# Four adjacency tiles rounded in one pass, and reciprocals turned one stage later

### What does this kernel compute?

```python
# three GCN layers, then residual and layer norm
h = relu(adj @ (x @ W1) + b1)
h = relu(adj @ (h @ W2) + b2)
x = layernorm(x + adj @ (h @ W3) + b3)
# attention with 8 heads of 32, the scores multiplied by a mask
q, k, v = x @ Wq.T + bq, x @ Wk.T + bk, x @ Wv.T + bv      # split into heads
s = (q @ k.T) * 32 ** -0.5 * (adj + adj)
ctx = softmax(s) @ v
out = layernorm(x + ctx @ Wo.T + bo)
```

### What was edited?

ScalarE rounds all four adjacency tiles in stage 6; before, it rounded three there and the fourth in stage 7. GpSimd's subtractions stay in their stages. In all iterations but the last, the transposes of a part's widened reciprocals move from directly behind its context to the next stage, behind the turns of that stage and ahead of its scores. The context now signals `pv_made` itself with its last matmul, and the transposes signal a semaphore of their own, `rinv_turned`, on which VectorE waits.

```diff
-FIRST_SPLITS, SPLITS = {4: (0, 1), 8: (2, 3)}, {6: (0, 1, 2), 7: (3,)}
+FIRST_SPLITS, HIGH, LOW = {4: (0, 1), 8: (2, 3)}, {6: (0, 1, 2, 3)}, {6: (0, 1, 2), 7: (3,)}
...
-        def splits_in(b, pair):
+        def splits_in(b, pair, table):
...
-            return (FIRST_SPLITS if b < 0 else SPLITS).get(pair, ())
+            return (FIRST_SPLITS if b < 0 else table).get(pair, ())
...
-                            pe.matmul(bank[DH * h:DH * (h + 1), k * P:(k + 1) * P], v_use[:, c, col:col + DH],
...
+                            last = pe.matmul(bank[DH * h:DH * (h + 1), k * P:(k + 1) * P], v_use[:, c, col:col + DH],
...
+                last.then_inc(pv_made, 1)
...
                     last = pe.transpose(context_bank(part)[:, n:n + P], rinv_wide[:, k, :], ident[:])
-                last.then_inc(pv_made, 1)
+                last.then_inc(rinv_turned, 1)
...
                     turn(b, first)
                     turn(b, second)
+
+                    if b != B - 1:
+                        turn_reciprocals(part_at(b, second, CTX_LAGS))
                     if (b, p) != STACK_LAST_AT:
                         scores(b, first)
                         scores(b, second)
                     if p not in CONTEXT_LAST:
                         context(joint)
-                        turn_reciprocals(joint)
+                        if b == B - 1:
+                            turn_reciprocals(joint)
...
                     if p in CONTEXT_LAST:
                         context(joint)
-                        turn_reciprocals(joint)
+                        if b == B - 1:
+                            turn_reciprocals(joint)
...
-                    for t in splits_in(b, p):          # ScalarE
+                    for t in splits_in(b, p, HIGH):
...
-                    dve.wait_ge(pv_made, part.n)       # widen_reciprocals
+                    dve.wait_ge(rinv_turned, part.n)
...
-                dve.wait_ge(pv_made, part.n + 1)       # copy_reciprocals
+                dve.wait_ge(rinv_turned, part.n + 1)
...
-                    if b >= 0 and SPLIT_IN_FRONT in splits_in(b, p):   # GpSimd
+                    if b >= 0 and SPLIT_IN_FRONT in splits_in(b, p, LOW):
...
-                    for t in splits_in(b, p):                          # GpSimd
+                    for t in splits_in(b, p, LOW):
```

More of the change, by code:

```diff
@@ L277, in gcn_attention_kernel @@
         copied_act, copied_dve = sem("copied_act"), sem("copied_dve")
-        rinv_raw, rinv_ready, pv_made, rinvT_ready, ctx_ready = (
-            sem("rinv_raw"), sem("rinv_ready"), sem("pv_made"), sem("rinvT_ready"), sem("ctx_ready"))
+        rinv_raw, rinv_ready, pv_made, rinv_turned, rinvT_ready, ctx_ready = (
+            sem("rinv_raw"), sem("rinv_ready"), sem("pv_made"), sem("rinv_turned"), sem("rinvT_ready"), sem("ctx_ready"))
         ctx_hi, ctx_split = sem("ctx_hi"), sem("ctx_split")
@@ L840, in context @@
                             turned_slot = probsT[:, turned_place(part.graph, GROUP * (part.first + k) + h), :]
-                            pe.matmul(bank[DH * h:DH * (h + 1), k * P:(k + 1) * P], v_use[:, c, col:col + DH],
-                                      turned_slot[:, c * P:(c + 1) * P],
-                                      start=(c == 0), stop=(c == NT - 1), tile_position=(0, DH * h))
+                            last = pe.matmul(bank[DH * h:DH * (h + 1), k * P:(k + 1) * P], v_use[:, c, col:col + DH],
+                                             turned_slot[:, c * P:(c + 1) * P],
+                                             start=(c == 0), stop=(c == NT - 1), tile_position=(0, DH * h))
+                last.then_inc(pv_made, 1)
             def turn_reciprocals(part):
```

### What does the profiler show before the change?

The page is one execution under the profiler, slowest core; times in us unless marked ns, Lnnn a source line. Parts: engine busy times, 40 slices in busy tenths (PEclk is TensorE's granted clock), DMA queues, the critical chain, the costliest instruction groups (busy, mean ns, idle before and its releaser), DMA issues.

```text
span 1121.4 us, 29965 instructions
## 1 busy us (share of the span) xinstructions
PE 1096.9 (98%) x10529; PEld 968.4 (86%) x10529; DVE 877.5 (78%) x2310; ACT 813.6 (73%) x1824; POOL 499.7 (45%) x1070
## 2 busy tenths in 40 slices
PE   8799999999999999999999999999999999999997
PEld 7688898988989888898988988888898988989875
DVE  3558787787878778787787878777887787877898
ACT  4257777777777877778777777776777777776785
POOL 3326264361734526254361734626254362633243
PEclk9999999999999999999999999999999999999999
DMA  6496968959697695877949787695977949576560
GB/s 170 83 154 108 151 114 118 157 105 158 106 139 136 108 156 108 135 139 113 171 91 150 120 133 133 111 157 108 140 130 116 154 107 158 108 108 112 96 133 20
DMA packets 270467, 140.50 MB, mean 125 GB/s; under 512 B 193384, under 2 KB 229360, under 8 KB 270320
## 3 DMA queue, kind: packets, MB, share of 16 engines
q1 hardware_dynamic: 270320, 138.60, 73.7%
HBM read 51.52 MB, written 15.73 MB: 60 GB/s over the span
## 4 chain that ended last, share of the span: by engine, by line
PE 81%; DVE 9%; issue 4%; ACT 4%; POOL 2%; DMA 0%; SPq 0%; DVEq 0%; POOLq 0%; ACTq 0%
PE job L669 35%; PE turn L813 15%; PE score L792 9%; PE ctx_ps L841 8%; PE job L743 8%; PE ctx_ps L669 4%; DVE probs L1072 2%; PE ctx_ps L851 2%; DVE stats L1217 2%; DVE y L1164 1%; ACT probs L941 1%; DVE y L1209 1%; ACT probsT L926 1%; POOL adjT_l L1372 1%; DMA adj_in<-in_adj 0%
## 5 line engine op out<-in xcount | busy, mean ns | idle before, releaser
L941 ACT ACTIVATE probs<-probs,shift 128x512 f32<-128x512 f32 x512 | 366.3, 717 | 76.5 <-POOL shift L1335 76.3
L1072 DVE CUSTOM_DVE_ANT_0 probs<-score,mask 128x512 f32<-128x512 f32 x512 | 332.0, 686 | 85.9 <-PE score L792 85.9
L1335 POOL TENSOR_SCALAR shift<-rowmax 128x1 f32<-128x1 f32 x512 | 110.9, 222 | 450.1 <-DVE rowmax L1072 447.5
L926 ACT ACTIVATE probsT<-turn 128x512 f32<-128x512 f32 x368 | 216.1, 587 | 93.0 <-PE turn L813 93.0
L813 PE MATMUL turn<-ident,probs 128*128 128x128 f32 x1984 | 261.0, 273 | 5.8 <-ACT probsT L926 3.3
L813 PEld LDWEIGHTS turn<-ident,probs 128*128 128x128 f32 x1984 | 226.6, 140 | 27.4 <-issue 7.2
L792 PE MATMUL score<-k_stack,q_stack 128*128 128x512 f32 x496 | 175.8, 434 | 0.2
L841 PEld LDWEIGHTS ctx_ps<-probsT,v_use 128*32 128x32 f32 x4064 | 106.8, 110 | 23.2 <-issue 22.9
L841 PE MATMUL ctx_ps<-probsT,v_use 128*32 128x128 f32 x4064 | 124.8, 274 | 0.0
L1201 DVE TENSOR_TENSOR prod_l<-job,prod_h 128x512 fp32r<-128x512 f32 x96 | 65.0, 690 | 59.1 <-ACT prod_h L968 58.3
L941 ACT ACTIVATION_READ_ACCUMULATOR probs<-probs,shift 128x1 f32 x512 | 97.7, 191 | 0.0
(11 more groups left out here) (155 smaller groups left out, 2521.3 us busy)
## 6 DMA issues: line engine op xcount, KB each, us to landing
mask<-in_adj SPq DMA_DIRECT2D x64, 256.0 KB, 4.3
k_stack<-k_h SPq DMA_DIRECT2D x62, 256.0 KB, 5.6
k_stack<-k_l SPq DMA_DIRECT2D x62, 256.0 KB, 8.4
adj_in<-in_adj SPq DMA_DIRECT2D x240, 64.0 KB, 2.6
q_stack<-q_h SPq DMA_DIRECT2D x60, 256.0 KB, 11.3
q_stack<-q_l SPq DMA_DIRECT2D x60, 256.0 KB, 12.0
x_in<-in_x SPq DMA_DIRECT2D x16, 512.0 KB, 14.3
out<-y SPq DMA_DIRECT2D x64, 128.0 KB, 3.5
```

The costliest lines, as they stand in the source:

```text
L926: act.activation(probsT[:, turned_place(g, k), :], turn_bank(g, k)[:], ACT.Copy).then_inc(copied_act, 1)
L941: act.activation(ring, ring, ACT.Exp, bias=shift[:, k % 8:k % 8 + 1], scale=SCORE_SCALE, accum_out=rowsum[:, step // 2 % 2, column:column ...
L1072: dve.tensor_tensor_reduce(probs[:, soft(b, i), :], score_ps[i % 2][:], mask[:, t, :], 1.0, float(np.finfo(np.float32).min), ALU.mult, ALU ...
L1335: pool.tensor_scalar(shift[:, h:h + 1], rowmax[:, h:h + 1], -SCORE_SCALE, None, ALU.mult).then_inc(shift_ready, 1)
```

### How fast was the old version?

| what | value |
|---|---|
| median of 3 executions | 1123.5 us (1122.01 to 1124.97) |
| profiled execution, its own time | 1123.22 us |
| its span in the trace | 1121.4 us |
| granted clock of TensorE, mean | 0.997 |
| TensorE (PE) busy | 1096.9 us, 98% |
| VectorE (DVE) busy | 877.5 us, 78% |
| ScalarE (ACT) busy | 813.6 us, 73% |
| GpSimd (POOL) busy | 499.7 us, 45% |

### Did it help?

Run time stayed within half a per cent, up by 0.16%.

The changed kernel takes 1124.6 us (median of 20, 1123.17 to 1126.6) against 1122.67 us (median of 20, 1121.32 to 1124.97) for the kernel before. The ratio is 1.0016, 95% interval 1.001 to 1.0022: slower by about 1.8 us by the ratio, a small loss, but one that is measured.

The account below looks back on a forecast made before the run. The prediction took TensorE, busy 98% of the span, to bound the kernel; rounding and reciprocals each summed to 0. It forecast 1123.0 us, range 1119.0 to 1126.5.

Parts of the forecast that it names:

- a sum of zero: Whole change: 0 for the rounding plus 0.22 + 0.15 - 0.37 = 0 for the reciprocals.
- the rounding is worth nothing: ScalarE, stage 6: the added rounding of about 0.6 us fits a 1.28 us idle gap; later exponentials hardly move; 0 gained.
- The way to a slower end: Graphs without ScalarE's gap: the fourth rounding delays exponentials and turns by 0.55 us, 14 times, giving 1131 us.
- the gap behind a context doesn't vanish: TensorE behind a context: the extra 0.15 us looks like a drain of narrow matmuls, paid by following turns or job.
- The hope of 9 us: If the 0.15 us behind some 60 contexts vanished, 9 us would be won, giving 1114 us; chance 15%.
- costs it the same wherever it stands: TensorE, where the change acts: busy 98% of the span, the moved work takes equal time in any place.
- 0.22 + 0.15 - 0.37 = 0: Moved reciprocals: transposes at 0.22 us plus 0.15 us drain paid by turns or a job, minus 0.37 us behind the context.
- The term of the drain: Behind a context on TensorE: 0.15 us for leaving narrow matmuls, taken as equal ahead of turns or a job.

### Why was the prediction right in part and wrong in direction?

The forecast was 1123.0 us, half a microsecond below the 1123.5 us then known for the kernel before, "within 0.3%" as the likeliest case, and a sum of zero. The kernel came out 1.8 us slower, ratio 1.0016 (1.001 to 1.0022): within 0.3%, inside the range of 1119.0 to 1126.5 us, but on the other side. The half microsecond of gain had no term behind it: the sum itself said no change.

**The main cause.** The loss comes from moving the transposes of the reciprocals away from the context (64 narrow matmuls in a row on TensorE). With them moved alone the kernel took 1123.83 us, ratio 1.0011 (1.0002 to 1.0019); with the rounding moved alone it took 1122.24 us, ratio 0.9999 (0.999 to 1.0008). The traces place most of it at stage 10, where a job (full matmuls of the graph layers) now stands directly behind the context. There are two parts. TensorE pays for leaving the narrow matmuls whatever comes next, and the job pays 0.19 us (six matmuls in 1.58 instead of 1.39 us) where the transposes paid 0.15 (0.37 instead of 0.22). So 0.04 to 0.05 us are lost in each of 14 graphs, 0.6 us in all. And the job takes an operand from GpSimd that comes late in some graphs (in 18 of 56, over the four kernels with moved transposes at this place, it delayed the scores). Ahead of the job the transposes filled such a wait, and a late graph paid nothing for them; now they stand behind it and cost up to 0.22 us more. Over the four kernels whose stage 10 changed, the mean loss there is (0.068 + 0.067 + 0.094 + 0.101) / 4 = 0.083 us a graph, or 1.2 us for 14. Over the two in which it did not, it is 0.00. The other three moved places cost about 0.04 us a graph together, 0.6 us. The sum is 1.8 us.

**Right: the rounding is worth nothing.** It was argued that the fourth rounding fits into 1.28 us in which ScalarE waits for a shift, and that what it leaves behind is bound by GpSimd. The idle time in the graph shown shrank to 0.74 us, a new wait of 0.49 us for a shift appeared where the rounding had been, TensorE's wait of 0.23 us became 0.21, and the rounding alone measured 0.9999. The way to a slower end that was named, exponentials delayed by the rounding to 1131 us, did not happen.

**Right: the gap behind a context doesn't vanish.** The 0.15 us was read as the drain of the narrow matmuls, to be paid by whatever follows. Behind the contexts of stages 2, 6 and 14, where eight turns (transposes of the probabilities) follow, exactly that happened: at stage 14 transposes and turns took 0.37 + 0.87 us, then 0.22 + 1.02 us, and the scores of the three stages behind these contexts have a median step of 0.00. The hope of 9 us, if it vanished, was rightly held small. The trace agrees here with the Trainium skill, TensorEngine Tiling (Array Packing), section Tiling Modes, Key Properties, which states that a change of the tiling mode drains TensorE; the trace shows TensorE's weight loads idle for 0.20 us behind a context.

**Wrong: the moved work "costs it the same wherever it stands".** This holds only where TensorE doesn't wait next to it. The prediction said that turns or a job start 0.2 us earlier and found no harm or use in it. But the job of stage 10 can't get ahead of its operand, which comes 2.92 us after the second score of stage 10 on average and up to 3.74. Where it is late, the scores of stage 11 come 1.73 us behind the operand in the kernels whose transposes stay ahead of the job, and 1.95 us behind it in those whose transposes moved: 0.22 us are lost where the sum had 0. The operand comes as late without the change (2.93 us on average in the kernels where the transposes stay); what the change takes away is useful work during the wait. This is about 0.6 us of the loss.

**Wrong: "0.22 + 0.15 - 0.37 = 0" for a job.** The term of the drain was read behind transposes and carried unchanged to a job with another kind of operands. It measures 0.19 us there, which is another 0.6 us over 14 graphs.

**Open.** The kernels that move the reciprocals of stages 2, 6 and 14 lose 0.01 to 0.02 us more ahead of the scores of stages 0, 1 and 4, and none of the three that leave those in place does. Why is not known; the scores of stage 1 don't even stand directly behind a moved transpose. How much of the loss stage 10 carries rests on the traces and not on the timings. With only the transposes of stage 10 left in place the kernel took 1122.93 us, ratio 1.0005 (0.9996 to 1.0013), and with only those moved it took 1123.12 us, ratio 1.0009 (1.0 to 1.0017): both intervals hold a loss that is mostly at stage 10 and one that is alike at all four. With those put behind the job the trace shows the loss, but the timing (1123.11 us against 1122.81, ratio 1.0, 0.9991 to 1.0009) lies below the 1.2 us that the traces give to stage 10, and no run shows why.

### What carries over to other kernels?

Here TensorE was busy 98% of the time, and moving two of its instructions gained nothing. Ask which neighbours a moved instruction now separates and which it brings together, and price each such pair from a row where just that pair stands. Then ask on which side of a wait it stands: ahead of the wait it can be free, behind it it is paid in full, even if the operand is late in only some of the iterations. So look at the slack of each operand over all iterations and not in one. And for differences of a tenth of a per cent, compare a fixed mark stage by stage in the two traces: a step of 0.04 us that returns in every iteration can be told from one-off events of a microsecond, which the spans alone can't show.

### What did the runs show of the hardware?

- The gap that TensorE pays when it leaves narrow matmuls (128 rows by 32 columns) for full ones depends on what follows: 0.15 us ahead of 128x128 float32 transposes, 0.19 us ahead of fp32r matmuls of 512 columns (1.58 us for six behind a context, 1.39 behind transposes). TensorE's weight loads show it as a gap of 0.20 us.
- Two executions of nearly the same program can differ by over 1 us from one spell of low clock: between 56 and 60 us the granted clock was 0.57 in the trace of before and 1.00 in that of after, with TensorE busy 3.96 and 3.91 of the 6 us ahead of it. The kernels with the reciprocals moved alone (0.58) and with stage 10 alone (0.57) had that spell too, the other three runs did not; it doesn't follow the change.
